# Another order of every engine's steps in a two-layer mixture-of-experts kernel

## The edit

Only the order tables and the list of `warm` matmuls change; the code of every step stays. The new order comes from a search that, in its model of the kernel, counts signals of TensorE as held up behind rows of POOL's transfers. Every engine's table is permuted: SyncE, TensorE, VectorE, ScalarE and POOL. The `warm` list has 72 entries in place of 66 (35 in place of 31 before the first expert pass, 16 in place of 15 before the recurrence, 21 in place of 20 after it). The diff, cut to its core:

```diff
 WARM = [
     ("q1", 30, 512, "tile"),
-    ("q3", 8, 512, "tile"),
-    ("q3", 10, 512, "tile"),
-    ("issued", 9, 512, "tile"),
...
+    ("q1", 51, 512, "tile"),
     ("q3", 12, 512, "tile"),
...
     "sp": """
-tw.70 tload.74 tw.71 tload.75 tw.72 tload.76 tw.73 tload.77 tw.74 tload.78 tw.75 yload.8 tload.79 tw.76 yload.9 yload.10 yload.11 tw.77 yload.12
-tload.80 tload.81 tw.78 tw.79 tw.80 tw.81 yload.13 yload.14 yload.15 wload.3 wload.4 wload.5 wload.6 eload.0 eload.1 eload.2 eload.3 eload.4 eload.5
+tload.73 tw.70 tload.74 tw.71 tload.75 tw.72 tload.76 tw.73 tload.77 tw.74 tload.78 tw.75 tw.76 tload.79 yload.8 yload.9 yload.10 tload.80 tw.77
...
     "pe": """
-tdown.5 tup.7 tdown.6 tdown.7 tturn.8 tturn.9 tup.8 tturn.10 tup.9 tup.10 tturn.11 tdown.8 tdown.9 tup.11 tturn.12 tdown.10 tturn.13 tup.12 tdown.11
-tup.24 aconv.0 tturn.26 tup.25 tturn.27 tup.26 tdown.24 tdown.25 tdown.26 tturn.28 tup.27 tturn.29 tup.28 tup.29 tdown.27 tdown.28 tdown.29 tturn.30
...
+tup.7 tdown.5 tdown.6 tdown.7 tturn.8 tturn.9 tup.8 tup.9 tturn.10 tdown.8 tup.10 tturn.11 tdown.9 tup.11 tturn.12 tdown.10 tturn.13 tup.12 tdown.11
+tup.31 tturn.32 tdown.29 tdown.30 tup.32 tturn.33 aturn1.1 tdown.31 tup.33 tdown.32 tturn.34 aconv.0 tdown.33 tup.34 tturn.35 aconv.1 tup.35 tturn.36
+tup.40 tdown.39 aq.1 tdown.40 ak.1 av.1 aturn4.0 aup.0 aturn3.1 aup.1 aup.2 aup.3 adown.0 aturn1.2 aconv.2 aturn1.3 aturn1.4 pturn.6 aconv.3 aconv.4
...
     "dve": """
-tn.14 ty.8 txb.12 ty.9 txb.13 tx.12 tn.15 ty.10 tx.13 tn.16 txb.14 ty.11 tx.14 txb.15 tn.17 ty.12 tn.18 tx.15 txb.16 ty.13 tn.19 tx.16 txb.17 tx.17
...
+tx.11 tn.14 ty.9 txb.13 tx.12 tn.15 ty.10 txb.14 tn.16 tx.13 ty.11 txb.15 tn.17 tx.14 ty.12 txb.16 tn.18 tx.15 ty.13 tx.16 tn.19 txb.17 tx.17 tn.20
...
     "pool": """
-home.45 home.46 home.47 send.56 send.57 send.58
-send.59 home.48 home.49 send.60 send.61 send.62 send.63 home.50 home.51 home.52 home.53 home.54 home.55 home.56 home.57 home.58 home.59 home.60 home.61
-home.62 home.63 home.64 home.65 home.66 home.67 home.68 home.69 home.70 home.71 home.72 home.73 home.74 send.64 send.65 send.66 send.67 home.75 home.76
-send.68 send.69 send.70 send.71 home.77 home.78 home.79 home.80 home.81 send.72 send.73 send.74 send.75 send.76 send.77 send.78 send.79 send.80 send.81
+send.50 send.51 apow3.7 ppow.2 ppow.3 home.41 home.42 home.43 home.44 send.52 send.53 send.54 home.45 home.46 home.47 send.55 send.56 send.57 send.58
+send.59 send.60 send.61 send.62 send.63 home.48 home.49 home.50 home.51 home.52 home.53 home.54 home.55 home.56 home.57 home.58 home.59 home.60 home.61
+home.62 home.63 home.64 home.65 home.66 home.67 home.68 home.69 home.70 home.71 home.72 home.73 home.74 send.64 home.75 send.65 home.76 send.66 home.77
+send.67 home.78 home.79 home.80 home.81 send.68 send.69 send.70 send.71 send.72 send.73 send.74 send.75 send.76 send.77 send.78 send.79 send.80 send.81
```

More of the change, by code:

```diff
@@ L86 @@
     ("q1", 30, 512, "tile"),
-    ("q3", 8, 512, "tile"),
-    ("q3", 10, 512, "tile"),
-    ("issued", 9, 512, "tile"),
-    ("issued", 10, 512, "tile"),
-    ("issued", 11, 512, "tile"),
     ("q1", 44, 512, "tile"),
+    ("q1", 51, 512, "tile"),
     ("q3", 12, 512, "tile"),
-    ("q3", 14, 512, "tile"),
+    ("q3", 15, 512, "tile"),
     ("q3", 16, 512, "tile"),
+    ("issued", 16, 512, "tile"),
+    ("issued", 17, 512, "tile"),
+    ("issued", 18, 512, "tile"),
+    ("issued", 18, 512, "tile"),
+    ("issued", 19, 512, "tile"),
+    ("issued", 20, 512, "tile"),
+    ("issued", 21, 512, "tile"),
+    ("issued", 21, 512, "tile"),
     ("issued", 22, 512, "tile"),
     ("issued", 23, 512, "tile"),
-    ("issued", 23, 512, "tile"),
+    ("issued", 24, 512, "tile"),
     ("issued", 24, 512, "tile"),
@@ L101 @@
     ("issued", 26, 512, "tile"),
-    ("issued", 26, 512, "tile"),
+    ("issued", 27, 512, "tile"),
     ("issued", 27, 512, "tile"),
@@ L105 @@
     ("issued", 29, 512, "tile"),
-    ("issued", 29, 512, "tile"),
+    ("issued", 30, 512, "tile"),
     ("issued", 30, 512, "tile"),
@@ L129 @@
     ("rstd", 1, 512, "down"),
-    ("rstat", 4, 512, "down"),
+    ("rxb", 1, 512, "down"),
+    ("rxb", 2, 512, "down"),
     ("rinv", 1, 512, "down"),
     ("q3", 30, 512, "ring"),
[L133 to L151, removed]
+    ("q3", 32, 512, 51),
+    ("issued", 104, 512, 51),
+    ("issued", 105, 512, 51),
+    ("issued", 105, 512, 51),
+    ("issued", 106, 512, 51),
+    ("issued", 107, 512, 51),
+    ("issued", 108, 512, 51),
+    ("issued", 108, 512, 51),
+    ("issued", 109, 512, 51),
+    ("issued", 110, 512, 51),
+    ("issued", 111, 512, 51),
+    ("issued", 111, 512, 51),
+    ("issued", 112, 512, 51),
+    ("issued", 112, 512, 51),
+    ("issued", 112, 512, 51),
+    ("issued", 112, 512, 51),
+    ("issued", 112, 512, 51),
+    ("estat", 49, 512, 51),
+    ("estat", 51, 512, 51),
+    ("estat", 54, 512, 51),
 ]
@@ L156 @@
 tw.0 tw.1 tw.2 tw.3 tload.0 tload.1 tload.2 tload.3 tload.4 tload.5 tload.6 tload.7 tw.4 tw.5 tw.6 tw.7 tw.8 tw.9 tw.10 tw.11 tload.8 tload.9 tload.10
-tload.11 tload.12 tload.13 tload.14 tload.15 tload.16 tw.12 tload.17 tw.13 tload.18 tw.14 tw.15 tload.19 tw.16 tload.20 tw.17 tload.21 tw.18 tload.22
-tw.19 tload.23 tw.20 tload.24 tw.21 tw.22 tload.25 yload.0 tload.26 yload.1 tw.23 tw.24 tload.27 tload.28 tw.25 tload.29 tw.26 tw.27 tload.30 tload.31
-tw.28 tload.32 tload.33 tload.34 tw.29 tw.30 tw.31 tw.32 tload.35 tw.33 tload.36 tload.37 tload.38 tw.34 tw.35 tload.39 tload.40 tw.36 tw.37 tw.38
+tload.11 tload.12 tload.13 tload.14 tload.15 tload.16 tw.12 tload.17 tload.18 tw.13 tw.14 tw.15 tload.19 tw.16 tload.20 tw.17 tload.21 tw.18 tload.22
@@ L160 @@
+tw.19 tload.23 tw.20 tload.24 tw.21 tload.25 tw.22 tload.26 yload.0 tw.23 yload.1 tload.27 tw.24 tload.28 tw.25 tload.29 tw.26 tload.30 tw.27 tw.28
+tload.31 tw.29 tload.32 tload.33 tw.30 tload.34 tw.31 tload.35 tw.32 tw.33 tload.36 tload.37 tw.34 tw.35 tload.38 tload.39 tw.36 tload.40 tw.37 tw.38
 tw.39 tw.40 wload.0 wload.1 wload.2 yload.2 yload.3 yload.4 yload.5 yload.6 yload.7 fill.0 fill.1 fill.2 fill.3 fill.4 fill.5 tw.41 tw.42 tw.43 tw.44
-tload.41 tload.42 tload.43 tload.44 tload.45 tload.46 tload.47 tload.48 tload.49 tload.50 tload.51 tw.45 tw.46 tw.47 tw.48 tload.52 tw.49 tload.53
@@ L166 @@
[L166 to L169, removed]
@@ L170 @@
-wload.31 eload.29 eload.30 eload.31""",
+tload.41 tload.42 tload.43 tload.44 tload.45 tload.46 tload.47 tload.48 tload.49 tload.50 tload.51 tw.45 tw.46 tw.47 tload.52 tw.48 tw.49 tw.50
+tload.53 tload.54 tload.55 tw.51 tw.52 tw.53 tload.56 tw.54 tload.57 tload.58 tw.55 tw.56 tw.57 tw.58 tw.59 tload.59 tw.60 tload.60 tload.61 tw.61
+tload.62 tload.63 tw.62 tload.64 tload.65 tw.63 tload.66 tload.67 tw.64 tload.68 tw.65 tload.69 tw.66 tload.70 tw.67 tload.71 tw.68 tload.72 tw.69
+tload.73 tw.70 tload.74 tw.71 tload.75 tw.72 tload.76 tw.73 tload.77 tw.74 tload.78 tw.75 tw.76 tload.79 yload.8 yload.9 yload.10 tload.80 tw.77
@@ new lines @@
+yload.11 yload.12 tw.78 tload.81 tw.79 tw.80 tw.81 yload.13 yload.14 yload.15 wload.3 wload.4 wload.5 wload.6 eload.0 eload.1 eload.2 eload.3 eload.4
+eload.5 wload.7 wload.8 fill.6 eload.6 wload.9 eload.7 wload.10 fill.7 eload.8 wload.11 eload.9 wload.12 fill.8 eload.10 wload.13 eload.11 fill.9
+eload.12 wload.14 wload.15 wload.16 eload.13 wload.17 eload.14 eload.15 wload.18 wload.19 wload.20 wload.21 wload.22 yload.16 yload.17 yload.18
+yload.19 yload.20 yload.21 yload.22 yload.23 store.0 store.1 store.2 store.3 store.4 store.5 store.6 store.7 eload.16 eload.17 eload.18 eload.19
@@ L171 @@
+eload.20 eload.21 wload.23 wload.24 eload.22 wload.25 eload.23 wload.26 eload.24 wload.27 eload.25 wload.28 eload.26 wload.29 wload.30 eload.27
+eload.28 wload.31 eload.29 eload.30 eload.31""",
     "pe": """
 cen.0 pscore.0 pscore.1 pturn.0 pscore.2 rrank.0 pturn.1 pturn.2 pturn.3 pscore.3 pscore.4 pscore.5 rbase.0 pturn.4 pturn.5 pscore.6 pscore.7 rrank.1
-tturn.0 tturn.1 tup.0 tturn.2 tup.1 cen.1 tdown.0 tturn.3 tup.2 tdown.1 tturn.4 tup.3 tdown.2 tturn.5 tup.4 tdown.3 tup.5 tturn.6 tdown.4 tturn.7 tup.6
@@ L178 @@
[L178 to L197, removed]
@@ L252 @@
-ey.27 estat.31 enm.30 ex.29 ey.28 enm.31 eout.27 erelv.58 ex.30 eout.28 erelv.59 egate.30 erelv.60 egate.31 ey.29 erelv.61 eout.29 ex.31 ey.30 erelv.62
-erelv.63 eout.30 ey.31 eout.31""",
+tturn.0 tturn.1 tup.0 tturn.2 tup.1 cen.1 tturn.3 tdown.0 tup.2 tdown.1 tturn.4 tup.3 tdown.2 tup.4 tdown.3 tturn.5 tdown.4 tturn.6 tup.5 tturn.7 tup.6
+tup.7 tdown.5 tdown.6 tdown.7 tturn.8 tturn.9 tup.8 tup.9 tturn.10 tdown.8 tup.10 tturn.11 tdown.9 tup.11 tturn.12 tdown.10 tturn.13 tup.12 tdown.11
+tturn.14 tup.13 tdown.12 tturn.15 tup.14 tdown.13 tturn.16 tup.15 tturn.17 tdown.14 tturn.18 tup.16 tturn.19 tdown.15 tturn.20 tup.17 tdown.16 tturn.21
@@ new lines @@
+tup.18 tdown.17 tturn.22 tup.19 tdown.18 tturn.23 tup.20 tdown.19 tturn.24 tup.21 tup.22 tturn.25 tdown.20 tdown.21 tup.23 tup.24 tturn.26 tdown.22
```

(55 more changed lines are left out.)

135 lines of the change are left out of this document (55 added, 80 removed).

## What the kernel has to compute

```python
x = x + 0.5 * _L0_ffn_ref(_layernorm(x), ...)    # top-1 of 8 experts, 128 -> 512 -> 128, gelu, every token served
x = x + _L0_attn_ref(_layernorm(x), ...)         # grouped conv, q/k/v with two cumulative sums, 128 -> 512 -> 128 gelu
x = x + 0.5 * _L0_ffn_ref(_layernorm(x), ...)    # the same 8 experts again
x = x + 0.5 * _L1_ffn_ref(_layernorm(x), ...)    # top-1 of 16 experts, capacity 1.25*T/16, relu
x = x + _L1_attn_ref(_layernorm(x), ...)         # linear recurrence along the sequence, then layernorm
x = x + 0.5 * _L1_ffn_ref(_layernorm(x), ...)    # the same 16 experts again
```

## Where the time went without the edit

| | before |
|---|---|
| median of 3 runs | 721.05 us (717.59 to 725.55) |
| profiled execution | 723.43 us, span 722.1 us |
| TensorE busy | 629.8 us (87%) |
| VectorE busy | 443.5 us (61%) |
| ScalarE busy | 329.8 us (46%) |
| POOL busy | 368.2 us (51%) |
| granted TensorE clock, mean | 0.948 |

### One profiled run, no edit

How to read it: one execution, slowest core, us unless ns; L and a number is a source line. 1 busy time by engine, 2 the same in 40 slices (tenths; PEclk the granted TensorE clock), 3 DMA queues, 4 the chain that set the end, 5 groups by cost and what they waited for, 6 DMA issues and landing times.

```text
span 722.1 us, 12749 instructions
## 1 busy us (share of the span) xinstructions
PE 629.8 (87%) x3604; PEld 480.8 (67%) x3604; DVE 443.5 (61%) x1800; ACT 329.8 (46%) x1030; POOL 368.2 (51%) x375
## 2 busy tenths in 40 slices
...
GB/s 294 281 177 141 152 228 155 146 106 224 20 0 38 133 7 76 93 115 190 192 203 202 40 214 93 100 183 139 197 111 167 41 107 96 85 84 150 136 36 13
DMA packets 85236, 93.22 MB, mean 129 GB/s; under 512 B 12036, under 2 KB 64934, under 8 KB 84912
## 3 DMA queue, kind: packets, MB, share of 16 engines
...
HBM read 63.62 MB, written 33.49 MB: 134 GB/s over the span
## 4 chain that ended last, share of the span: by engine, by line
PE 42%; DVE 17%; POOL 15%; DMA 12%; issue 10%; ACT 2%; SPq 1%; ACTq 0%; DVEq 0%; POOLq 0%
POOL xs L1546 10%; PE ps L856 6%; PE ps L849 6%; PE ps L784 6%; PE ps L776 5%; POOL y L1550 4%; PE ps L824 4%; PE ps L831 4%; PE ps L727 3%; DMA y<-xu,x 2%; DMA x<-xs 2%; PE ps L685 2%; PE ps L798 2%; DMA y<-yt,xi 1%; DMA xi<-xs 1%
## 5 line engine op out<-in xcount | busy, mean ns | idle before, releaser
L1546 POOL DMA_INDIRECT xs<-X,IDX x128 | 126.7, 990 | 110.2 <-issue 55.1
L1439 ACT ACTIVATE ht<-ps,CL 128x128 f32<-128x128 f32 x328 | 92.5, 374 | 99.5 <-PE ps L776 98.9
L1550 POOL DMA_INDIRECT y<-yt,xi x82 | 81.2, 990 | 65.0 <-DVE yt L1183 53.1
L776 PE MATMUL ps<-xt,w1s 128*128 128x128 f32 x656 | 92.1, 289 | 0.7 <-DVE xt L1177 0.7
L784 PE MATMUL ps<-W,ht 128*128 (+1 forms) x656 | 88.7, 283 | 2.1 <-ACT ht L1439 1.6
L784 PEld LDWEIGHTS ps<-W,ht 128*128 128x128 f32 x656 | 82.2, 198 | 5.9 <-issue 5.8
L776 PEld LDWEIGHTS ps<-xt,w1s 128*128 128x128 f32 x656 | 85.4, 204 | 1.1 <-DVE xt L1177 0.9
L876 PE MATMUL ps<-MT,KC 128*128 128x512 f32 x132 | 66.5, 650 | 3.7 <-DMA xs<-X,IDX 1.6
L1537 POOL TENSOR_TENSOR sma<-sma,MH 128x4 f32<-128x4 f32 (+1 forms) x24 | 31.8, 1327 | 56.1 <-DVE sma L906 41.7
L1496 ACT ACTIVATE hb<-ps 128x320 f32<-128x320 f32 x64 | 27.4, 432 | 56.2 <-PE ps L849 56.2
L1489 ACT ACTIVATE w1s<-x,SE 128x128 f32<-128x128 f32 (+1 forms) x66 | 27.6, 483 | 53.1 <-DVE SE L1286 53.1
...
## 6 DMA issues: line engine op xcount, KB each, us to landing
...
```

The lines of the kernel that those rows point to most:

```text
L776: r = e.matmul(ps[TILE_BANKS[i % n]][:, c * P:(c + 1) * P], W1[i % NW1][:, c * P:(c + 1) * P], XTT[i % NX][:, :], start=True, stop=True)
L1439: r = e.activation(HT[i % NHT][:, c, :], ps[TILE_BANKS[i % len(TILE_BANKS)]][:, c * P:(c + 1) * P], ACT.Gelu, bias=CL[:, bass.ds(r0 * 4 + ...
L1546: return e.indirect_dma_start(dst, bass.IndirectOffsetOnAxis(ap=IDX[:, n:n + 1], axis=0), X[:, n, 0:w], None, bounds_check=hi, oob_is_err= ...
L1550: return e.indirect_dma_start(dst, bass.IndirectOffsetOnAxis(ap=ix, axis=0), src, None, bounds_check=hi_home, oob_is_err=False, engine_sem ...
```

## Forecast, written ahead of the run

The prediction took TensorE as the busiest engine, 629.8 of 722.1 us, with only its idle time able to shift. Its terms summed as 721 - 5 - 3 + 2 = 715 us, with a range of 703 to 726 us.

## On the chip

The kernel now needs 1.2% more time.

The changed kernel takes 728.18 us (median of 10 runs, 726.08 to 732.51), the kernel before 719.21 us (10 runs, 717.59 to 725.55). The ratio is 1.0116 with a 95% interval of 1.0086 to 1.0146: slower by about 9 us. The profiled execution of the changed kernel took 726.12 us, with a span of 724.8 us.

A forecast was written before the change was run, and what follows sets the result against it.

The forecast's parts named there:

- Grouping earlier sends ahead of `home.48`: Late second tile stage: earlier sends grouped ahead of that scatter, one of the moves behind the expected 5 us gain.
- Half of TensorE's 9.4 us wait for a normalised tile: Late second tile stage: half of TensorE's longest wait for a normalised tile comes back, 5 us gained.
- The sends spread between the last scatters: Late second tile stage: four sends spread between the last scatters instead of in a block, part of the 5 us gain.
- The load `yload.8` behind `tload.79`: Late second tile stage: this load moved behind that tile load, part of the 5 us gain.
- The run of sends: Sends at 411 to 441 us, about 1.28 us apart: POOL's own pace, stays unchanged.
- The first pass: First tile stage, TensorE at 47.3 of 60 us in its first half: `tn` and `tturn` earlier, 3 us gained.
- the moved attention work: Half an attention chunk moves from the tile stage to where VectorE has 48.4 of 60 us: 2 us lost.
- the expert passes: The two expert stages: reordered slightly, nothing counted for them.
- The other side: 180 to 300 us: later attention chunks starve TensorE, 9 us added, tile stages give nothing, 730 us; slower by over 1% 0.15.

## Afterwards

### Why the prediction was wrong

**The main cause.** The new order puts steps that have to wait in front of steps that are ready, in the second pass of tiles. With only that pass in the new order (and the 32 sends that end it) the kernel was 1.26% slower (1.0126, 1.0070 to 1.0182), as much as the whole change (1.0116). Three pieces of it were each put alone into the kernel before:

- Ten steps of VectorE. Its copy of the turned tile 59 (`tx.59`) now stands behind the normalising of tile 61 (`tn.61`), which waits for a load that waits for a scatter home (`home.50`): 1.0058 (1.0037 to 1.0079). VectorE stands still for 3.3 us with the copy ready.
- On POOL the scatters of tiles 48 and 49 behind four sends of 1.28 us each, 5.1 us: 1.0044 (1.0023 to 1.0064). The loads of tiles 59 and 60 reuse the buffers that these scatters empty, so both come late. VectorE's copy of tile 58, ready since 343 us, stands behind their normalising until 349.9 us, and TensorE waits 5.5 us for it.
- The tail of the pass, from about tile 70 on, on all engines. On POOL the last scatters stand ahead of four sends, and on VectorE the routing that those sends need stands behind the last tile: 1.0034 (1.0011 to 1.0057). POOL is saturated there, 39 transfers of 1.28 us in a row, and gets two holes, 2.3 us in all; the last send comes 2.26 us later. That these holes, and not another step of the tail, are the cost is read from the trace; POOL's table was not changed alone.

The first two make the same hole, at 344 to 352 us, so they needn't add up. With either alone TensorE's granted clock behind it is 0.50, and eight matmuls take 1.9 us instead of 1. In the changed kernel TensorE is busy for 4.91 of these 8 us, against 6.38 in the old order.

With all three pieces taken out of the changed kernel it is 0.60% slower than before (1.0026 to 1.0093) in place of 1.16%. So by the middle values, whose intervals are wide, these pieces carry about half of the loss. The traces place the other half: the last of the 32 sends starts at 441.33 us in the changed kernel, 437.45 with the three pieces undone and 436.43 in a kernel with the old order up to there. From that send to the first send of the second expert pass the changed kernel takes 138.5 us, and 138.0 with the pieces undone; six kernels with the old order there take 131.3 to 133.4. These 5 us or more lie in the first expert pass and the recurrence behind it, and no single step of them was tried.

**Grouping earlier sends ahead of `home.48` was counted on the side of the gain.** This step failed outright. It costs 0.44% by itself. The prediction read the diff, but didn't follow who waits for the moved steps: the tile loaded eleven later needs that scatter. It didn't look at the order of VectorE's steps in the second pass at all, and ten of them cost 0.58%.

**Half of TensorE's 9.4 us wait for a normalised tile was to come back late in the second pass: 5 us.** The wait was read from a total over the span and placed by guess at the tile load that the chain shows at 383.90 us. The timeline of the kernel before has it right before 74.69 us, early in the first pass; around that load TensorE had 1 us of idle to win back:

```profile
74.69 0.47 PE L766 MATMUL ps<-KC,xh 128*128 128x128 f32 x1 [9.39 <-DVE xh L1163]
```

```profile
378.00:389.00 11.00, 10.04 (x91) 9.64 (x89) 6.21 (x23) 6.86 (x23) 4.74 (x5) 1.00 0.89 265
```

Behind it came a wait of 1.45 us and ten microseconds at a clock of 0.66, which other executions with the same order there don't show.

**The sends spread between the last scatters were to help.** The new order of the tail makes the pass 2.3 us longer. The load `yload.8` behind `tload.79`, named with them, was moved only together with that tail.

**The run of sends was to stay as it is, at POOL's own pace.** The pace did stay at 1.28 us. But where an engine sets the end by its pace, each hole in its queue counts in full, and the prediction looked for none.

**The first pass was to give 3 us, because `tn` and `tturn` come earlier, and the moved attention work to take 2.** They don't come earlier at its start: TensorE's first turn of a tile is at 44.02 us instead of 39.85, and the one behind its longest wait at 75.74 instead of 74.69. Further on the stretch did get faster in the traces: the first send behind attention starts at 261.0 us instead of 267.5. The whole time didn't get shorter: with the first pass and attention in the new order alone, the kernel took 1.0028 times as long (1.0 to 1.0056). The gain is lost before the second pass is well under way. In the changed kernel the fourth scatter of the second pass starts at 320.78 us against 320.87 in the old order, and the sends behind it (`send.52`) at 323.66 against 323.19. What gates them was not tried.

**Nothing was counted for the expert passes.** Right for the second: alone in the new order it gives 1.0010 (0.9982 to 1.0037). The first failed: together with the recurrence it gives 1.0035 (1.0009 to 1.0061) alone, and in the traces of the changed kernel this part holds the second half of the loss.

**The other side.** The prediction's way to a slower kernel, TensorE starved in 180 to 300 us, gave 730 us. That this lies near the 728.18 measured is luck: TensorE was busier there in the changed kernel, 104.3 us of 120 against 101.0.

**What stays open.** Cut into four parts, each alone in the new order, the change adds up to 1.99% against 1.16% measured together; the whole was measured in another series than the parts, and each interval is 0.3 to 0.6% to either side. Why the first expert pass and the recurrence take longer, and why by more in the changed kernel (138.5 us) than when they alone are new (136.7), is not known; each is one execution. Whether the added `warm` matmuls have a share in it was not tried apart from the order. Whether signals of TensorE are held up behind POOL's transfers, the idea of the search, was not measured.
